# Group norm and attention over eight cores: order of loads, jobs and warm-up products in the prologue, and of sums and statistics in the steps

### Which function is being tuned?

```python
# x: (16, 256, 32, 32) float32; 8 groups, 8 heads, N = 1024, d = 32; all weights (256, 256)
xn = _group_norm(x, gn_scale, gn_bias).reshape(B, Cc, N)
q = jnp.einsum('oc,bcn->bon', wq, xn) + bq[None, :, None]
k = jnp.einsum('oc,bcn->bon', wk, xn) + bk[None, :, None]
v = jnp.einsum('oc,bcn->bon', wv, xn) + bv[None, :, None]
...
attn = jnp.einsum('bhcn,bhcm->bhnm', q, k) * (1.0 / jnp.sqrt(jnp.float32(d)))
attn = jax.nn.softmax(attn, axis=-1)
out = jnp.einsum('bhnm,bhcm->bhcn', attn, v).reshape(B, Cc, N)
out = jnp.einsum('oc,bcn->bon', wo, out) + bo[None, :, None]
return x + out.reshape(B, Cc, H, W)
```

### What does the change do?

- Loads: the weights are issued once the first quarter of the first image is there (before: two quarters); the second image's load is issued behind the weights, before the stacking transfers of the prologue.
- ScalarE rounds only wq and wk before x, wv after x, wo behind the prologue's parts.
- The products for the output bias leave the prologue and become a job of step 0.
- The first value job becomes a job of the prologue: its first tile stands before the norms of k's second half, its second tile before the bound; wv's remainder is taken after the first drain of q.
- Warm-up products (128x128, their result is overwritten) are put on TensorE: 4 after the first quarter of x, 3 after the last, and 1, 2, 1, 2 along the chain mean, variance, rstd, offset.
- The statistics of the second image stand in steps 1 to 6 (before 3 to 12), its x in steps 11 to 14 (before 13 to 16).
- Four kinds of sums jobs move one step earlier, into odd steps, with some norms and one output job moved or given another bank.

```diff
--- before.py
+++ after.py
@@ -73,37 +73,37 @@
 PROLOGUE = [
-    (6, ("mean",)), (7, ("var",)), (3, ("bias",)), (0, ("q", 0, 0, 1)), (1, ("k", 0, 0, 1)), (4, ("k", 1, 0, 1)),
+    (6, ("mean",)), (7, ("var",)), (0, ("q", 0, 0, 1)), (1, ("k", 0, 0, 1)), (4, ("k", 1, 0, 1)),
     (2, ("norm", "q", 0, 0, 1)), (5, ("q", 1, 0, 1)), (3, ("norm", "k", 0, 0, 1)), (2, ("norm", "k", 1, 0, 1)),
-    (3, ("norm", "q", 1, 0, 1)), (7, ("bound", 0, 1)),
+    (3, ("norm", "q", 1, 0, 1)), (6, ("v", 0, 1)), (7, ("bound", 0, 1)),
 ]
 PROLOGUE_DRAINS = [
-    ("mean",), ("var",), ("bias",), ("q", 0, 0, 1), ("k", 0, 0, 1), ("norm", "q", 0, 0, 1), ("norm", "k", 0, 0, 1),
+    ("mean",), ("var",), ("q", 0, 0, 1), ("k", 0, 0, 1), ("norm", "q", 0, 0, 1), ("norm", "k", 0, 0, 1),
     ("norm", "k", 1, 0, 1), ("norm", "q", 1, 0, 1), ("bound", 0, 1), ("k", 1, 0, 1), ("q", 1, 0, 1),
...
 FIRST_JOBS = [
-    (0, 6, ("v", 0, 0)), (0, 7, ("v", 1, 0)), (1, 6, ("v", 2, 0)), (2, 7, ("v", 3, 0)), (3, 6, ("q", 0, 1, 0)),
-    (5, 6, ("k", 1, 1, 0)), (6, 7, ("norm", "q", 0, 1, 0)), (7, 6, ("k", 0, 1, 0)), (7, 7, ("mean",)),
-    (8, 7, ("norm", "k", 1, 1, 0)), (9, 6, ("q", 1, 1, 0)), (9, 7, ("var",)), (10, 7, ("sums", 1)),
-    (11, 7, ("norm", "k", 0, 1, 0)), (12, 7, ("norm", "q", 1, 1, 0)), (13, 7, ("bound", 1, 0)),
-    (17, 6, ("q", 0, 0, 1)), (18, 7, ("sums", 2)), (19, 6, ("k", 1, 0, 1)), (20, 7, ("norm", "q", 0, 0, 1)),
+    (0, 7, ("v", 1, 0)), (0, 6, ("bias",)), (1, 6, ("v", 2, 0)), (2, 7, ("v", 3, 0)), (3, 6, ("q", 0, 1, 0)),
+    (3, 7, ("mean",)), (4, 7, ("var",)), (5, 6, ("k", 1, 1, 0)), (6, 7, ("norm", "q", 0, 1, 0)),
+    (7, 6, ("k", 0, 1, 0)), (8, 7, ("norm", "k", 1, 1, 0)), (9, 6, ("q", 1, 1, 0)), (9, 7, ("sums", 1)),
+    (10, 7, ("norm", "k", 0, 1, 0)), (12, 7, ("norm", "q", 1, 1, 0)), (13, 7, ("bound", 1, 0)),
+    (17, 6, ("q", 0, 0, 1)), (17, 7, ("sums", 2)), (19, 6, ("k", 1, 0, 1)), (20, 7, ("norm", "q", 0, 0, 1)),
     (21, 6, ("k", 0, 0, 1)), (22, 7, ("norm", "k", 1, 0, 1)), (23, 6, ("q", 1, 0, 1)),
-    (24, 7, ("norm", "k", 0, 0, 1)), (25, 6, ("v", 0, 1)), (25, 7, ("norm", "q", 1, 0, 1)), (26, 7, ("sums", 3)),
+    (24, 7, ("norm", "k", 0, 0, 1)), (25, 6, ("v", 0, 1)), (25, 7, ("sums", 3)), (26, 7, ("norm", "q", 1, 0, 1)),
     (27, 6, ("v", 1, 1)), (27, 7, ("bound", 0, 1)), (29, 6, ("v", 2, 1)), (31, 6, ("v", 3, 1)),
...
 SECOND_JOBS = [
-    (1, 6, ("q", 0, 1, 0)), (2, 7, ("sums", 0)), (3, 6, ("k", 1, 1, 0)), (4, 7, ("norm", "q", 0, 1, 0)),
+    (1, 6, ("q", 0, 1, 0)), (1, 7, ("sums", 0)), (3, 6, ("k", 1, 1, 0)), (4, 7, ("norm", "q", 0, 1, 0)),
     (5, 6, ("k", 0, 1, 0)), (6, 7, ("norm", "k", 1, 1, 0)), (7, 6, ("q", 1, 1, 0)), (8, 7, ("norm", "k", 0, 1, 0)),
-    (9, 6, ("out", 0, 0, 1)), (9, 7, ("norm", "q", 1, 1, 0)), (10, 7, ("sums", 1)), (11, 6, ("out", 1, 0, 1)),
-    (11, 7, ("bound", 1, 0)), (13, 6, ("out", 0, 1, 1)), (15, 6, ("out", 1, 1, 1)), (18, 7, ("sums", 2)),
-    (26, 7, ("sums", 3)), (29, 6, ("out", 0, 0, 0)), (30, 7, ("out", 1, 0, 0)),
+    (9, 6, ("out", 0, 0, 1)), (9, 7, ("sums", 1)), (10, 7, ("norm", "q", 1, 1, 0)), (11, 6, ("out", 1, 0, 1)),
+    (11, 7, ("bound", 1, 0)), (13, 7, ("out", 0, 1, 1)), (15, 6, ("out", 1, 1, 1)), (17, 7, ("sums", 2)),
+    (25, 7, ("sums", 3)), (29, 6, ("out", 0, 0, 0)), (30, 7, ("out", 1, 0, 0)),
 ]
...
-STATS_STEPS, AGGREGATE_STEP, RSTD_STEP, GAINS_STEP, X_STEPS = (3, 4, 5, 6), 7, 11, 12, (13, 14, 15, 16)
+STATS_STEPS, AGGREGATE_STEP, RSTD_STEP, GAINS_STEP, X_STEPS = (1, 1, 2, 2), 3, 5, 6, (11, 12, 13, 14)
@@ -188,7 +188,8 @@
...
-    return MB // 2 * bd.b + len([j for s, _, j in bd.jobs if s <= step and j[0] == "v"])
+    return 1 + sum(j[0] == "v" for i in range(bd.b) for _, _, j in JOBS[i]) + \
+        sum(j[0] == "v" for s, _, j in bd.jobs if s <= step)
@@ -331,15 +332,15 @@
...
                 sp.dma_start(xs[:, 0, t, 0:HALF], x[0, P * t:P * t + P, 0:HALF]).then_inc(x_first[t][0], 16)
-            sp.wait_ge(x_first[CT - 1][0], 16)
+            sp.wait_ge(x_first[0][0], 16)
             for n, w in (("q", wqT), ("k", wkT), ("v", wvT), ("o", woT)):
...
             sp.dma_start(head_sb[:, :], heads).then_inc(heads_loaded, 16)
+            sp.dma_start(xs[:, 1], x[1].rearrange("(t p) n -> p t n", p=P)).then_inc(x_loaded, 16)
...
                 stack(Before, kind, h, 0, 1)
-            sp.dma_start(xs[:, 1], x[1].rearrange("(t p) n -> p t n", p=P)).then_inc(x_loaded, 16)
             load_shift(0, 0)
@@ -464,10 +465,11 @@
...
             nc.scalar.activation(unread[:, :], ones[:, 0:1], ACT.Exp)
-            for n in "qkvo":
+            for n in "qk":
                 round_weight(n)
...
                 round_x(0, i)
+            round_weight("v")
             firsts = [(job, p) for p, (_, job) in enumerate(PROLOGUE) if job[0] in ("q", "k")]
@@ -476,6 +478,8 @@
...
             round_part(Before, *firsts[3])
+            copy_values(Before, ("v", 0, 1), Before.number(("v", 0, 1)) - 1)
+            round_weight("o")
@@ -499,7 +503,7 @@
...
                             act.wait_ge(wo_split, 1)
-                            act.wait_ge(job_filled, Before.number(("bias",)))
+                            act.wait_ge(job_filled, BODIES[0].number(("bias",)))
                         nc.scalar.activation(probs[:, T % RING, 2 * h:2 * h + 2, :], st[h][:, :, :], ACT.Exp,
@@ -717,8 +721,6 @@
...
             for job in PROLOGUE_DRAINS:
-                if job == ("bound", 0, 1):
-                    split_weight("v")
                 drain(Before, job, Before.number(job) - 1)
@@ -731,9 +733,10 @@
...
                             split_x(0, CT * i + t)
-                elif job == ("bias",):
                     dve.wait_ge(heads_loaded, 16)
                     nc.vector.tensor_copy(same_head[:, :], head_sb[:, 0:D]).then_inc(constants, 1)
+                elif job == ("q", 0, 0, 1):
+                    split_weight("v")
             row_maxima(0)
@@ -747,8 +750,9 @@
...
                     if not bd.last:
-                        if s in STATS_STEPS:
-                            statistics(bd.b + 1, STATS_STEPS.index(s))
+                        for i in range(len(CHUNKS)):
+                            if s == STATS_STEPS[i]:
+                                statistics(bd.b + 1, i)
                         if s == AGGREGATE_STEP:
@@ -799,9 +803,6 @@
...
-            def first_value_tile():
-                value_tile(banks[BANK[len(PROLOGUE)]], 0, 0)
-
             def row_maxima(G, g, drained, copied):
@@ -811,8 +812,7 @@
...
                     pe.wait_ge(job_drained, drained)
-                    if copied:
-                        pe.wait_ge(values_copied, copied)
+                    pe.wait_ge(values_copied, copied)
                     for j in range(HQ):
@@ -830,7 +830,6 @@
...
                         ins.then_inc(first_settled, 1)
-                        first_value_tile()
                 with pe.Else():
@@ -880,7 +879,7 @@
...
                     pe.wait_ge(weights_split, 3)
-                    for e in range(int(nth == len(PROLOGUE)), 2):
+                    for e in range(int(nth < len(PROLOGUE)), 2):
                         ins = value_tile(bank, i, e)
@@ -945,21 +944,39 @@
...
+            def warm_up(products):
+
+                for i in range(products):
+                    nc.tensor.matmul(st[0][:, 0, 0:P], group_mean[:, :], group_mean[:, :], start=True, stop=True)
+
             pe.wait_ge(constants, 1 + P // D)
+            pe.wait_ge(x_first[0][0], 16)
+            warm_up(4)
+            pe.wait_ge(x_first[CT - 1][NH - 1], 16)
+            warm_up(3)
             for p, (_, job) in enumerate(PROLOGUE):
-                if job == ("bound", 0, 1):
+                if job == ("norm", "k", 1, 0, 1):
+                    first_values = Before.number(("v", 0, 1)) - 1
+                    bank_free(first_values)
                     pe.wait_ge(x_split, len(CHUNKS))
                     pe.wait_ge(weights_split, 3)
-                    bank_free(Before.number(job))
-                    first_value_tile()
+                    value_tile(banks[BANK[first_values]], 0, 0)
                 fill(Before, job, p)
+                if job == ("mean",):
+                    warm_up(1)
+                elif job == ("var",):
+                    warm_up(2)
+                    pe.wait_ge(rstd_ready, 1)
+                    warm_up(1)
+                    pe.wait_ge(offset_ready, 1)
+                    warm_up(2)
             pe.wait_ge(stacked["q"][0][0], STACKED)
...
                 products_of_first_step(e).then_inc(scores_ready, 1)
-            row_maxima(0, 0, len(PROLOGUE_DRAINS), 0)
+            row_maxima(0, 0, len(PROLOGUE_DRAINS), 1)
```

### What does the profiler show before the change?

One profiled execution on the slowest core, in us unless ns is written; L12 is line 12 of the kernel. 1 busy time (PEld: TensorE's weight loads), 2 busy tenths in 40 slices (PEclk: granted clock), 3 DMA queues, 4 the chain that ended last, 5 costly groups with the idle time before them and its releaser, 6 DMA issues.

```text
span 228.9 us, 3288 instructions; the slowest of 8 cores (227.2 to 228.9 us)
## 1 busy us (share of the span) xinstructions
PE 203.2 (89%) x1200; PEld 106.5 (47%) x1200; DVE 175.5 (77%) x222; ACT 165.9 (72%) x182; POOL 55.7 (24%) x30
## 2 busy tenths in 40 slices
PE   0159589999995999999999999999999999999993
PEld 0157476755532353455565555555544333334532
DVE  0586420699779999999289958999699469879984
ACT  2096248698896996889778888997667978977530
POOL 8517525200360026000800052004300530043000
PEclk9999758999999999999999999999999999999999
DMA  5624547033330002333100013342011200000022
GB/s 129 167 76 160 208 165 205 3 139 137 140 137 1 3 0 92 140 137 139 46 3 3 0 48 115 140 159 96 3 39 55 92 0 0 4 0 0 3 92 92
DMA packets 10260, 18.12 MB, mean 79 GB/s; under 512 B 1280, under 2 KB 2304, under 8 KB 10240
## 3 DMA queue, kind: packets, MB, share of 16 engines
q1 hardware_dynamic: 9808, 17.33, 21.8%
q10 hardware_dynamic: 432, 0.53, 0.6%
HBM read 3.18 MB, written 2.10 MB: 23 GB/s over the span
## 4 chain that ended last, share of the span: by engine, by line
PE 49%; DVE 26%; issue 11%; ACT 7%; DMA 5%; DVEq 1%; SPq 1%; ACTq 0%
DVE acc_v L713 15%; PE st L930 15%; PE po L943 14%; PE pj L780 8%; ACT probs L503 6%; PE pj L842 3%; DMA xs<-x 3%; PE pj L876 3%; DMA probs<-woT 2%; PE st L876 2%; DVE scaled L558 2%; PE po L876 1%; PE po L842 1%; PE pj L988 1%; DVE part_l L667 1%
## 5 line engine op out<-in xcount | busy, mean ns | idle before, releaser
L503 ACT ACTIVATE probs<-st,neg_bound 128x1024 f32<-128x1024 f32 x128 | 135.8, 1115 | 35.1 <-PE st L930 28.8
L713 DVE TENSOR_TENSOR acc_v<-acc_v,probs 128x2048 f32<-128x2048 f32 x35 | 80.0, 2285 | 2.1 <-ACT probs L503 0.5
L930 PE MATMUL st<-qs,ks 128*128 128x512 f32 x252 | 77.8, 423 | 1.3 <-ACT probs L503 0.6
L400 POOL TENSOR_TENSOR acc_g<-probs 128x1024 f32<-128x1024 f32 x16 | 38.3, 2414 | 138.7 <-DVE acc_v L713 76.2
L943 PE MATMUL po<-probs,v 128*32 128x512 f32 x512 | 63.4, 600 | 0.0
L930 PEld LDWEIGHTS st<-qs,ks 128*128 128x128 f32 x252 | 42.3, 190 | 41.1 <-ACT probs L503 27.5
L943 PEld LDWEIGHTS po<-probs,v 128*32 128x32 f32 x512 | 12.5, 108 | 28.9 <-issue 28.6
L713 DVE TENSOR_TENSOR acc_v<-acc_g,probs 128x2048 f32<-128x2048 f32 x8 | 18.3, 2286 | 0.3 <-POOL acc_g L400 0.3
L532 DVE BATCH_NORM_STATS2 bn<-xs 128x6 f32<-128x512 f32 x8 | 5.3, 686 | 15.3 <-DMA xs<-x 15.3
L631 DVE STREAM_TRANSPOSE scratch<-pj 128x512 f32<-128x512 f32 x7 | 5.0, 716 | 14.4 <-PE pj L842 14.4
L667 DVE SCALAR_TENSOR_TENSOR part_l<-pj,vec,part_h 128x512 fp32r<-128x512 f32 x12 | 9.0, 747 | 3.9 <-ACT part_h L419 3.9
(11 more groups left out here) (143 smaller groups left out, 197.7 us busy)
## 6 DMA issues: line engine op xcount, KB each, us to landing
qs<-part_h SPq DMA_DIRECT2D x16, 256.0 KB, 2.7
ks<-part_h SPq DMA_DIRECT2D x12, 256.0 KB, 2.5
qs<-part_l SPq DMA_DIRECT2D x8, 256.0 KB, 2.5
ks<-part_l SPq DMA_DIRECT2D x6, 256.0 KB, 2.4
out<-xs SPq DMA_DIRECT2D x3, 512.0 KB, 2.8
ks<-oh SPq DMA_DIRECT2D x4, 256.0 KB, 3.2
xs<-x SPq DMA_DIRECT2D x1, 1024.0 KB, 7.3
xs<-x SPq DMA_DIRECT2D x2, 256.0 KB, 5.7
```

The costliest lines, as they stand in the source:

```text
L400: nc.gpsimd.tensor_tensor(acc_g[:, hs, :], probs[:, (T - 1) % RING, hs, :], probs[:, T % RING, hs, :], ALU.add).then_inc(added_g, 1)
L503: nc.scalar.activation(probs[:, T % RING, 2 * h:2 * h + 2, :], st[h][:, :, :], ACT.Exp, bias=neg_bound[:, g:g + 1], scale=SCALE).then_inc( ...
L713: nc.vector.tensor_tensor(acc_v[:, :, :], before[:, :, :], probs[:, T % RING, :, :], ALU.add).then_inc(added_v, 1)
L930: ins = nc.tensor.matmul(st[e][:, j, :], ks[:, g, 2 * e + j, P * m:P * m + P], qs[:, g, 2 * e + j, HALF * h:HALF * h + HALF], start=True, ...
```

### What were the times without the change?

| | |
|---|---|
| time, median of 3 (lowest to highest) | 231.16 us (231.13 to 231.39) |
| the profiled execution, its own time | 230.66 us |
| its span, slowest core (all cores) | 228.9 us (227.2 to 228.9) |
| TensorE (PE) busy | 203.2 us, 89% |
| VectorE (DVE) busy | 175.5 us, 77% |
| ScalarE (ACT) busy | 165.9 us, 72% |
| GpSimd (POOL) busy | 55.7 us, 24% |
| chain that ended last | PE 49%, DVE 26%, issue 11%, ACT 7%, DMA 5% |
| mean granted TensorE clock, cores 0 to 7 | 0.993 0.978 0.991 0.993 0.977 0.978 0.992 0.978 |

### Did it help?

New time over old: 0.974, so faster.

The changed kernel took 225.21 us (median of 4, 225.03 to 225.6) against 231.23 us (231.13 to 231.39) before: ratio 0.974, 95% interval 0.972 to 0.976. That is 6.0 us less; 5.6 were forecast. The profiled execution took 225.34 us, its slowest core (6) 223.6 us. Some executions of a kernel have one half of the chip slowed down; they are left out everywhere, which leaves two runs of one experiment.

The account below looks back on a forecast made before the run. A serial chain bounds the kernel up to the first exponential, then TensorE and VectorE in turns. 1.2 + 0.6 + 2.0 + 1.5 + 0.6 = 5.9, less some 0.3, about 5.6 us: 225.6 us, range 223.2 to 228.8.

Parts of the forecast that it names:

- a part of 0.3 us: Steps: later waits for TensorE, VectorE and the earlier sums were expected to take back some 0.3 us of 5.9.
- the strongest way to a slower kernel: Seven sections: earlier sums make TensorE wait about 1 us each for VectorE's additions, 232.6 us; slower by over 0.2%: 0.07.
- The head, 5.3 us in the sum: Prologue to second exponential: terms 1.2, 0.6, 2.0 and 1.5 us, expected mostly to carry to the end.
- the 3.8 counted: Way to the first exponential: terms 1.2, 0.6 and 2.0 us, moving it from 30.05 to about 26.2.
- The rounding of x: Prologue: without waiting for the last weights, and with wq split during the statistics, q and k start about 1.2 us sooner.
- The warm-up: First products of q: seven at the slow pace cost some 1.3 us; counted 0.6 because VectorE's remainders hold part.
- The path between the last norms and the bound: Prologue: six value products, 1.62 us, and the split of wv leave this path; counted 2.0 us.
- with six fewer: Between first and second exponential: six fewer slow value products and a granted clock less likely to fall give 1.5 us more.
- The granted clock was to fall less often: Between first and second exponential: a clock fall becomes less likely, part of the 1.5 us counted there.
- The early statistics, 0.6 us in the sum: Second image: 2.8 us of statistics move into VectorE's idle time; counted 0.6 us, since TensorE is then the limit.
- the gate: Second image: VectorE waited for it until 40.56 us; the early load opens this, within the 0.6 us term.
- The assumption that time won at the head carries to the end: Whole kernel: TensorE and VectorE are both nearly full after the first exponential, so head time should mostly carry through.

### Why the kernel became faster by nearly what was predicted, though not where

**The main cause**, with about half of the 6.0 us, is the move of the seven sums jobs (the products that turn the added exponentials into the softmax's denominators) one step earlier. In the kernel before, with nothing but these jobs and the norms, the variance and the output job beside them moved, the time from the sixth exponential to the last fell from about 169.3 to 166.8 us on every core, and the kernel took 229.08 and 229.27 us instead of 231.3 to 231.6. Put back in the changed kernel they cost 3.1 us (228.29 for 225.21). The prediction said that they would give nothing and might even take back a part of 0.3 us, and it named them as the strongest way to a slower kernel (TensorE would wait for VectorE's additions). The traces show the contrary: before, VectorE waited for TensorE. At step 10 TensorE did scores and a value product before the sums, so VectorE, done with its part of q, stood idle for 1.29 us until it could transpose the denominators, just ahead of the stretch in which it is the limit (normalisation, additions, bound, x). Timeline, kernel before, core 5:
```profile
61.55 1.19 PE L930 MATMUL st<-qs,ks 128*128 128x512 f32 x4
62.67 1.06 PE L943 MATMUL po<-probs,v 128*32 128x512 f32 x8
63.55 1.04 PE L842 MATMUL pj<-acc_v,ones 128*32 128x512 f32 x8
...
64.66 0.72 DVE L631 STREAM_TRANSPOSE scratch<-pj 128x512 f32<-128x512 f32 x1 [1.29 <-PE pj L842]
```

With the sums at step 9, directly behind q's products, that wait is gone, and in the changed kernel TensorE stood idle for 0.1 us in all ahead of the sums' 56 products, so it doesn't wait for the additions. Not every job gained: over all seven, VectorE's idle time ahead of the transposes was 14.4 us before, 8.5 with the jobs alone moved, and 9.5 in the changed kernel. What the steps gained is idle time of TensorE. Busy time from the sixth exponential to the last (PE first; its idle time is the rest of the stretch), kernel before, core 5:
```profile
47.91:217.20 169.29, 163.09 (x985) 79.40 (x984) 146.23 (x158) 138.49 (x147) 34.20 (x15) 1.00 0.17 61
```

then the kernel before with the jobs alone moved, core 4:
```profile
47.70:214.48 166.78, 163.04 (x985) 78.57 (x984) 147.01 (x160) 138.61 (x146) 36.26 (x15) 1.00 0.17 62
```

TensorE's work is the same, and its idle time falls from 6.2 to 3.7 us (2.9 in the changed kernel). With only the two jobs of step 9 (one in each image) back at step 10, the same stretch took 2.0 to 2.2 us longer on the cores whose granted clock stayed at 1.00, of 2.8 for all seven.

**The head, 5.3 us in the sum, gave 1.6 to 1.9.** With all of the head's changes and none of the steps' the kernel took 229.7 us, and the time from the sixth exponential to the last stayed at 169.5 us. On the mean of the cores the way to the first exponential gained 3.3 us of the 3.8 counted; what failed is the 1.5 us counted between the first exponential and the second, where nothing was gained. Step by step:

- The rounding of x was to come 1.2 us sooner; it came 0.55 sooner on the slowest core and 0.9 on the mean of the cores. The wait for the last weights (0.8 us in that sum) did go. The other 0.4, splitting wq in the shadow of the statistics, did not come: on the slowest core the offset of the group norm was ready at 13.67 us instead of 13.46. The core that the prediction read was an exception: on the other seven cores of the kernel before, wq was already split there, and GpSimd's small power instruction of the chain took 1.01 us beside that split, as it does on all cores of the changed kernel, instead of the 0.71 of this core. The statistics also began 0.3 us later (6.38 for 6.09). That the earlier weights delay x is only argued.
- The warm-up was counted at 0.6 us. Without the thirteen products the first exponential came 1.0 us later on the mean of the cores, but the kernel took 225.35 us, within its spread the same. On the slowest core of the changed kernel the products of q still ran in pairs 0.85 us apart until 17.6 us, while core 7 had pairs of 0.47 from 15.8. The Trainium skill's "TensorE: Matmul & The Clock Gate" (section "What's actually happening") says that the throttled state is the default and that activity lifts it; the quicker first products with warm-up agree with it.
- The path between the last norms and the bound was counted at 2.0 us. On the slowest core of each kernel the norms by head (`by_head`) were started at 25.00 us before and at 24.57 after; the bound's first reduction at 27.81 before and 25.33 after. So the interval shrank from 2.81 to 0.76 us: 2.05, the one term that had the right size (on the eight cores it was 2.6 to 2.8 us before and 0.75 after).
- Ahead of the second exponential 1.5 us more were to be won, "with six fewer" value products. The eight products of the output bias, which the change moves to just this place, were left out of the count. On the slowest core they lie on the chain:

Chain that ended last, kernel after, core 6 (start us, us, what):
```profile
28.02 2.71 PE pj L784 x12
30.74 1.50 PE pj L917 x8
32.23 1.92 PE st L929 x4
```

So the second exponential starts 5.8 us behind the first, not 4.0 as counted and not less than the 5.5 of before. The slow clock isn't the whole of it: where the granted clock stood at 1.00 from the first exponential on, the second followed by 3.2 to 3.3 us before and by 3.5 after (five cores each). Six value products fewer save 0.7 us there, and the eight bias products take 0.95. Timeline, kernel after, core 7:
```profile
27.73 0.39 PE L784 MATMUL pj<-wvl,xh 128*128 128x256 f32 x2
27.96 0.95 PE L917 MATMUL pj<-vec,probs 128*128 128x1 f32 x8
28.77 1.17 PE L929 MATMUL st<-qs,ks 128*128 128x512 f32 x4
```

- The granted clock was to fall less often. It did: from 28 to 32 us it was 0.50 to 0.81 on all eight cores before, and 0.53 to 0.57 on three and 1.00 on five after. But the metric is the slowest core, and that is one of the three:

Busy TensorE of two cores of the kernel after in the same stretches (us, PE busy (instructions), granted clock, DMA share, GB/s), first core 6:
```profile
28.00:32.00 4.00, 3.98 (x20) 0.53 0.63 231
32.00:36.00 4.00, 4.00 (x19) 0.62 0.08 31
```

then core 7:
```profile
28.00:32.00 4.00, 4.00 (x29) 1.00 0.54 200
32.00:36.00 4.00, 4.00 (x32) 1.00 0.02 4
```

A granted clock of 0.5 is the lower level, 1.2 GHz, and 1.0 is 2.4 GHz: core 6 ran nearly all of the first stretch at the lower one. Ahead of it TensorE had been busy for 2.15 us of four on core 6 and 2.29 on core 7, waiting on norms, bound and VectorE's drains; this case doesn't show what decides between them. From the first exponential to the sixth core 6 took 19.1 us and core 7 took 16.1. On the mean of the cores the head gained 2.7 us (46.9 to 44.2), on the latest core 1.2 (47.9 to 46.7).

**The early statistics, 0.6 us in the sum, are worth 1.5.** Putting them and x back cost 226.72 for 225.21 us. The prediction looked at the gate (VectorE idle until 40.56 us for the second image) and saw the right direction. What it missed stands in the trace of before, some 45 us later. Timeline, kernel before, core 5:
```profile
84.04 0.54 DVE L558 TENSOR_SCALAR scaled<-xs,gn 128x512 f32<-128x512 f32 x1
84.49 5.17 POOL L400 TENSOR_TENSOR acc_g<-probs 128x1024 f32<-128x1024 f32 x2 [17.98 <-ACT probs L503]
84.61 2.81 DVE L567 TENSOR_TENSOR xl<-scaled,xh 128x512 fp32r<-128x512 f32 x1
87.34 2.60 DVE L558 TENSOR_SCALAR scaled<-xs,gn 128x512 f32<-128x512 f32 x1
```

Two VectorE instructions that take 0.69 and 0.54 us elsewhere took 2.81 and 2.60 while GpSimd's two additions ran: 4.2 us in which VectorE was held. With x in steps 11 to 14 instead of 13 to 16 all eight instructions of this kind are over before those additions begin (longest 0.55 and 0.69 us). The Trainium skill's "SBUF — State Buffer", section "Who interferes with whom", says that VectorE and GpSimd share a pair of ports as an exclusive lock, for VectorE instructions in a two-port mode or with two SBUF inputs; this trace agrees, and the held instructions end 0.5 and 0.3 us behind the ends of the two additions (86.87 and 89.66 us). No kernel was built to part the collision from the crowding, but one core of the kernel before went without the collision. Timeline, kernel before, core 4:
```profile
83.20 0.54 DVE L558 TENSOR_SCALAR scaled<-xs,gn 128x512 f32<-128x512 f32 x1
83.78 0.69 DVE L567 TENSOR_TENSOR xl<-scaled,xh 128x512 fp32r<-128x512 f32 x1
84.22 4.85 POOL L400 TENSOR_TENSOR acc_g<-probs 128x1024 f32<-128x1024 f32 x2 [19.70 <-ACT probs L503]
```

From the nineteenth exponential to the twenty-third this core took 12.9 us and the other seven 14.3. So the collision is worth about 1.4 us there, nearly the whole 1.5. This is one core in one execution, and its granted clock had fallen just before (0.50 from 72 to 76 us), which cost it 1.7 us between the eleventh exponential and the nineteenth: what else that changed isn't shown.

**The sum** came out at 5.6 against 6.0 us by luck, because its errors cancelled: the head was overrated by 3.4 to 3.7 us, the sums jobs and the statistics together underrated by about 4. The assumption that time won at the head carries to the end did hold, for what was left of it at the sixth exponential: with the head alone changed, the steps behind it took as long as before.

### What carries over to other kernels?

Place a job by who waits for its result: look at the consumer's idle bracket just ahead of its busiest stretch, not only at whether the producer's inputs are ready. When work is moved out of a prologue, charge it where it lands, at the clock that the trace shows there. Scan an engine's list for one instruction with two durations (here 0.54 and 2.60 us): it tells of a collision that busy shares hide, since the held time counts as busy.

### What did the runs show of the hardware that was not expected?

- VectorE's held instructions: 0.54 to 2.60 us and 0.69 to 2.81 us beside two GpSimd additions of about 2.4 us each. A transpose out of PSUM (0.72 for 0.71 us) and the multiplication that reads PSUM (0.69) beside such additions were not stretched.
- GpSimd's power instruction on two values for each partition took 1.01 us where it began 0.24 us behind a VectorE subtraction of 0.68 us with two inputs in SBUF (seven cores before, all eight after), and 0.71 us on the one core where it began 0.55 us ahead of it.
- The granted clock differs between cores that run the same program with nearly the same waits: 0.53 against 1.00 from 28 to 32 us. Between the first exponential and the sixth these two cores differ by 3.0 us, while the steps behind it took 165.1 to 165.2 us on every core.
